# A decoder layer on eight cores: fewer idle matmuls in the head, aggregations and ScalarE copies in another order

## What was changed

Four edits. ScalarE rounds the whole transposed context of batch 0 (`high_T(0)`) before the four copies of M instead of between the second and the third. VectorE aggregates the statistics of the second batch before it normalizes the first. TensorE has 19 idle matmuls instead of 26 ahead of the first transpose (T1 of batch 0), and 3 instead of 8 ahead of the third (T2).

```diff
             self_exp(0)
-            fold(0)
-            fold(1)
             high_T(0)
-            fold(2)
-            fold(3)
+            for j in range(FOLDS):
+                fold(j)
             high_q(0, 0)
...
             stats(0, 0, X[:, 0, :])
             aggregate(0, 0)
             stats(0, 1, X[:, 1, :])
+            aggregate(0, 1)
             normalize(0, 0, xn[0][:, :], X[:, 0, :], xn1_done)
-            aggregate(0, 1)
             consume("T1", 0, 0)
...
-            idle(26)
+            idle(19)
             pe.wait_ge(const_s, 2)
             fill("T1", 0, 0)
...
             folds(0)
             folds(2)
-            idle(8)
+            idle(3)
             fill("T2", 0, 0)
```

## The computation

```python
x = x + self_attention(layernorm(x))                # 100 tokens, D=128, rotary, causal, one head
x = x + cross_attention(layernorm(x), ctx_768)      # 16 heads of 64, 1444 keys of width 96
x = x + ffn(layernorm(x))                           # 8-bit rounding, ternary 128x128 weight, bias
```

## Where the time went without the edit

| what | value |
|---|---|
| time, 3 runs | median 166.02 us, 165.66 to 182.5 |
| profiled execution: its own time | 165.73 us |
| its span, slowest core (all cores) | 163.9 us (162.9 to 163.9) |
| granted TensorE clock, each core | 1.00 |
| TensorE busy | 157.1 us, 96% |
| VectorE / ScalarE / GpSimd busy | 115.9 / 95.7 / 47.1 us |
| chain that ended last | PE 89%, DVE 4%, ACT 3%, issue 1% |
| idle matmuls (L1029) | 108, 16.1 us |

### Its profile

How to read it: one execution, slowest core, us unless ns; L and a number is a source line. 1 busy time by engine, 2 the same in 40 slices (tenths; PEclk the granted TensorE clock), 3 DMA queues, 4 the chain that set the end, 5 groups by cost and what they waited for, 6 DMA issues and landing times.

```text
span 163.8 us, 2718 instructions; the slowest of 8 cores (162.9 to 163.9 us)
## 1 busy us (share of the span) xinstructions
PE 157.1 (96%) x966; PEld 140.3 (86%) x966; DVE 115.9 (71%) x218; ACT 95.7 (58%) x146; POOL 47.1 (29%) x71
## 2 busy tenths in 40 slices
PE   8889988989999999999999999999999999999994
PEld 5578767879999999999888888889999999999873
DVE  1557668868966788778885779777985675557463
ACT  3016857765788658574857585756643666875300
POOL 3703980443244299920000000001400094000020
DMA  5999820000000000061000014013000000000000
GB/s 93 246 288 258 211 65 0 4 2 0 0 2 4 0 2 0 5 161 31 0 1 0 0 30 126 2 62 94 0 0 0 0 4 0 0 13 2 0 4 13
DMA packets 8221, 7.05 MB, mean 43 GB/s; under 512 B 3957, under 2 KB 7248, under 8 KB 8208
## 3 DMA queue, kind: packets, MB, share of 16 engines
q1 hardware_dynamic: 8208, 6.88, 16.8%
HBM read 5.35 MB, written 0.11 MB: 33 GB/s over the span
## 4 chain that ended last, share of the span: by engine, by line
PE 89%; DVE 4%; ACT 3%; issue 1%; POOLq 0%; POOL 0%
PE banks L1092 31%; PE banks L1129 29%; PE banks L957 9%; PE banks L1029 7%; PE banks L945 3%; PE banks L1002 2%; PE banks L990 2%; PE banks L926 1%; PE banks L1038 1%; ACT pr_hi L651 1%; PE banks L1052 1%; ACT banks L653 1%; DVE xn L689 1%; DVE acc L781 1%; ACT G L617 1%
## 5 line engine op out<-in xcount | busy, mean ns | idle before, releaser
L651 ACT ACTIVATE pr_hi<-banks 128x768 fp32r<-128x768 f32 (+2 forms) x50 | 40.6, 812 | 41.3 <-PE banks L1092 41.3
L727 DVE TENSOR_REDUCE maxes<-banks 128x1 f32<-128x482 f32 x69 | 44.5, 654 | 16.1 <-PE banks L957 15.6
L874 DVE TENSOR_TENSOR pr_lo<-banks,pr_hi 128x768 fp32r<-128x768 f32 (+3 forms) x43 | 38.5, 895 | 6.4 <-ACT banks L653 6.2
L653 ACT ACTIVATE banks<-banks 128x768 f32<-128x768 f32 (+2 forms) x44 | 35.5, 808 | 0.0
L1092 PE MATMUL banks<-q_lo,cT_hi 96*128 96x384 f32 (+1 forms) x96 | 26.8, 360 | 0.4 <-DVE pr_lo L874 0.4
L957 PE MATMUL banks<-cT_hi,q_hi 96*128 96x482 f32 x69 | 26.4, 384 | 0.4 <-ACT q_hi L621 0.4
L1129 PE MATMUL banks<-pr_hi,cN_hi 128*97 128x384 f32 (+1 forms) x96 | 26.7, 345 | 0.0
L1092 PE MATMUL banks<-q_hi,cT_hi 97*128 97x384 f32 (+1 forms) x96 | 25.6, 348 | 0.0
L1092 PE MATMUL banks<-q_hi,cT_lo 96*128 96x384 f32 (+1 forms) x96 | 25.3, 344 | 0.0
L1129 PE MATMUL banks<-pr_hi,cN_lo 128*96 128x384 f32 (+1 forms) x88 | 23.8, 344 | 0.0
L1129 PE MATMUL banks<-pr_lo,cN_hi 128*97 128x384 f32 (+1 forms) x88 | 23.8, 344 | 0.0
(11 more groups left out here) (129 smaller groups left out, 152.5 us busy)
## 6 DMA issues: line engine op xcount, KB each, us to landing
cT_raw<-in_ctxT SPq DMA_DIRECT2D x2, 568.5 KB, 10.1
cN_raw<-in_ctx SPq DMA_DIRECT2D x2, 528.0 KB
wqk<-in_wqk SPq DMA_DIRECT2D x2, 448.0 KB, 7.6
wvo<-in_wvo SPq DMA_DIRECT2D x2, 448.0 KB, 11.5
G_st<-G SPq DMA_DIRECT2D x2, 192.0 KB, 3.1
o_st<-o_sb SPq DMA_DIRECT2D x2, 150.0 KB, 2.5
r_st<-rrow SPq DMA_DIRECT2D x2, 150.0 KB, 3.8
q_hi<-negmax SPq DMA_DIRECT2D x18, 0.5 KB, 2.1
```

Source lines behind the costliest of these rows:

```text
L651: nc.scalar.activation(pr_hi[:, s % RING, part, 0:width], pair[:, part, :], ACT.Exp, scale=float(DH) ** -0.5).then_inc(hi_done, 1)
L653: nc.scalar.activation(full[:, part, :], pair[:, part, :], ACT.Exp, scale=float(DH) ** -0.5).then_inc(exp_done, 1)
L727: nc.vector.tensor_reduce(maxes[n][:, t, p:p + 1], here[:, 0:PW], AX.X, ALU.max).then_inc(misc_free, 1)
L874: low = nc.vector.tensor_tensor(pr_lo[:, r, part, 0:width], full, pr_hi[:, r, part, 0:width].bitcast(F32), ALU.subtract)
```

## Expected

TensorE is almost gapless after about 24 us, so only the serial head before it counts. The head gives 1.4 us with nothing given back: 166.0 - 1.4 = 164.6 us, range 163.6 to 166.0.

## On the chip

The kernel needs nearly the same time, 0.44% less.

| | before | changed |
|---|---|---|
| time, median of 20 runs each | 165.83 us | 164.87 us |
| ratio, 95% interval | | 0.9956, 0.9941 to 0.9972 |
| profiled execution, its own time | 165.73 us | 164.78 us |
| its span, slowest core (all cores) | 163.9 (162.9 to 163.9) | 163.0 (162.2 to 163.0) |
| TensorE busy, slowest core | 157.1 us | 155.6 us |

The interval of the ratio means 0.5 to 1.0 us less, the ratio itself 0.7; the medians differ by 0.96 us. The forecast was 1.4 us less. The predicted time, 164.6, is 0.3 us from the median, within the range. A part of that nearness is luck: the forecast started from 166.0, the median of three runs, and twenty runs gave 165.83.

The account below looks back on a forecast made before the run.

Parts of the forecast that it names:

- Fewer idles bring T1 forward by 1.3 us and the scores of the self-attention (S) by 1.2 to 1.5.: TensorE's head: nineteen idles end at about 4.96 us, so T1 comes about 1.3 us earlier, S 1.2 to 1.5.
- The second normalize was held up by GpSimd's memset.: VectorE, second batch: normalize took 1.23 us against 0.35, held by a memset ending at 8.02; now it ends near 6.1.
- Between S and T2 the chain shifts as a whole, and three idles instead of eight keep T2 on its input.: Serial chain before T2: eight idles took 1.00 us, three take about 0.4; T2, bound by its input, comes 1.4 us earlier.
- nothing given back later, since the loads land in time for the shifted uses: After the head: loads land in time for the shifted uses, so the whole 1.4 us saving stays.
- Rounding the context first costs nothing and lets the rest shift.: ScalarE: context lands at about 11.4 us, rounding (1.47 us) fills idle time, copies of M end near 14.7; no cost.
- The way to the other side, TensorE staying slow through the twelve idles, the folds and q.: TensorE at 0.22 instead of 0.11 us per idle adds up to 4 us against 1.4 saved: 168 us; no separate chance.

## Looking back

### Why the forecast of 1.4 us became 0.7 to 1.0

The kernel became faster because its head, all that precedes the first exponential of the cross attention, ends earlier on the slowest core: 24.59 instead of 25.47 us, and the 138.5 us behind it are the same in both. The cause is that TensorE has fewer idle matmuls in front of two transposes: seven fewer ahead of the first (T1, of the normalized input) let it start at 5.07 instead of 6.28 us, and five fewer ahead of the third (T2, of the input of the cross attention) let it start 2.57 instead of 2.87 us behind the folds. Tried alone, the edits ahead of T1 took 0.14 us off the mean span of the slowest core, the edit ahead of T2 0.39, and both together, with ScalarE's order of before, 0.66; all four edits took off 0.93. It is less than forecast because the time is that of the slowest of eight cores, and two delays that the forecast did not have, a load and TensorE's slow pace, take turns in holding one of them.

- *Fewer idles bring T1 forward by 1.3 us and the scores of the self-attention (S) by 1.2 to 1.5.* Right for the core of the profile (1.2 and 1.3). It was read from one core, though, and that core was one of the three on which all, or nearly all, of the 26 idles ran at the slow pace: they took 5.6 to 5.7 us there and 4.5 to 5.3 on the other five. The two cores of the changed kernel that were late in changing pace had T2 at 14.21 and 14.29 us, no earlier than the early ones of before (14.28 and 14.34).
- *The second normalize was held up by GpSimd's memset.* The rows bear it out: where T1 began at 6.24 us or later, the second T1 came 2.0 to 2.1 us after it, and where it began at 5.94 or earlier, 1.2 to 1.3; in the changed kernel the normalize takes 0.35 us, ahead of the memset. The Trainium skill, "SBUF — State Buffer", section "SBUF: two separate sides", has VectorE and GpSimd share a port pair, which some of VectorE's instructions need beside their own: whichever starts first holds it for its whole instruction while the other blocks. By that page the trace agrees: 1.23 us against 0.35, with an end 0.08 us behind the memset's. For the time it was small: T1 won 1.21 us and the folds 1.29, so 0.1 us.
- *Between S and T2 the chain shifts as a whole, and three idles instead of eight keep T2 on its input.* Half right. With that edit alone the slowest core was 0.39 us faster. But the chain does not shift as a whole, since the folds inside it hang on a load.
- *The step that failed: "nothing given back later, since the loads land in time for the shifted uses".* The prediction gives the landing of the context and not that of the second half of the folding weights (the second of two loads of the weights that the folds multiply). The same trace shows it: issued at 3.06, 9.2 us to landing, so 12.3, while the shifted folds want it at about 12.1 (11.1 and 1.0 for the first half). It landed at 12.7 to 13.0 on three cores of the changed kernel and cost them 0.5 to 0.8 us. One core of before had waited 0.36 us for it already, the core whose 26 idles were the shortest. With only the edits ahead of T1 the kernel ran into it on four cores and gained 0.14 us.
- *What is missing besides: the slow pace.* With the wait for that load taken away (the second half of the folds computed from the first half's weights), the mean span of the slowest core was 162.88 us instead of 163.05, where the wait alone, had it been all that was missing, would have given 0.6 to 0.7 us. The rest, about 0.5 us against the 162.3 to 162.4 of the other cores, is on cores whose TensorE is still at the slow pace in T1 and the QK projection (QK 0.96 and 1.05 us instead of 0.66, second T1 0.5 us later; on one of them 0.16 us of it because x landed later). That rests on the rows of those cores; no run here could set the moment of the change of pace. In the second trace of the changed kernel the slowest core had a third delay, x landing 0.55 us later than on the core of the profile, ahead of a wait of 0.45 us for the load.
- *Rounding the context first costs nothing and lets the rest shift.* The context landed about when the prediction had it, and the rounding started at 11.0 to 12.05 us, with the copies of M behind it ending at 14.3 to 15.1. On seven of the eight cores the first score matmuls stood no further behind T2 than before; on one they stood 0.15 us further, since the earlier rounding also brings GpSimd's subtraction of the context into the time in which VectorE rotates the second batch. That the rest needed the rounding first is not shown: with the old order the first score matmuls followed T2 at the same distance. The ratio to before was 0.9944 with the old order against 0.9956, while by the spans of the slowest core the old order was 0.27 us behind, with more cores waiting for the load; whether the order did that stays open.
- *The way to the other side, TensorE staying slow through the twelve idles, the folds and q.* It did not happen: the twelve idles took 1.51 us on all cores of both kernels. It stayed slow only up to the QK projection, on some cores. (By its own terms that sum ends at 166.0 - 1.4 + 4 = 168.6 us, not 168.) The Trainium skill, "TensorE: Matmul & The Clock Gate", section "What's actually happening", has the engine at 1.2 GHz until it has been busy for a while, and its activity monitor running free of the kernel's start. The trace fits both, by the spacings of 0.21 and 0.11 us and by the moment that differs from core to core.

Loading the second half of the folding weights ahead of the context, with the old order of the copies, did not mend it: T2 at 13.7 to 14.0 us on all cores, but the first score matmuls up to 1.0 us later behind T2, slowest core 163.29 us. With either order of these two loads, one of them is in the way of the head on some core.

### What to carry to other kernels

Where the time is that of the slowest of several cores, read the stage on all of them before summing: a saving on the slowest one counts only until the next core, and a fixed number of filler matmuls takes a different time on each. Before shifting a serial head forward, list the landing of every load that any of its instructions waits for, beside the time of its new use; one with less than a microsecond to spare is the next limit. A part tried alone shows where the limit has gone: here the edits ahead of T1 brought the latest start of the folds from 12.49 to 11.60 us and took only 0.14 us off the slowest core's span, since four cores then waited for the load.

### What the runs showed of the hardware

- The moment at which TensorE changes from 0.21 to 0.11 us per 256-column matmul varies by core and execution even with the same instructions from 0.78 us on: 26 idles took 4.43 to 5.71 us over the cores of two traces with 26 (the kernel before, and the one with only the idles ahead of T2 cut), and 19 took 3.62 to 4.21 over those of the six with 19.
- The same load of 448 KB, the second half of the folding weights, took 8.5 to 10.4 us from issue to landing on different cores and runs, behind the same loads and issued at 3.0 to 3.1 us each time. Moved ahead of the context it took 7.8 to 9.2 and was issued about half a microsecond earlier.
- A VectorE addition with both inputs in SBUF (the rotation's sum of the second batch) took 0.36 us on seven cores of before, where it began ahead of GpSimd's subtractions of two SBUF tensors, and 0.91 on the eighth, where it began 0.4 us behind the first of them. In the changed kernel it began while GpSimd was in the row of four such subtractions on every core and took 1.28 and 1.48 us on two cores, 0.69 to 0.76 on five and 0.36 on one. On core 3 of the changed kernel this pushed the first score matmuls back by 0.15 us (2.29 us after T2 instead of 2.14): by the program they wait for the copy of V behind the rotation. The timeline of that core:

```profile
13.63 3.97 POOL L476 TENSOR_TENSOR cT_lo<-cT_raw,cT_hi 96x108 fp32r<-96x108 f32 x4 [0.59 <-DVE xn L687]
...
14.69 1.48 DVE L709 TENSOR_TENSOR qk<-rt 128x200 f32<-128x200 f32 x1
...
16.09 0.28 DVE L842 COPY V<-banks 100x128 f32<-100x128 f32 x1
...
16.52 1.33 PE L1050 MATMUL banks<-cT_hi,q_hi 96*128 96x482 f32 x5
```
